# A transformer layer on eight cores: the first down stage as seven products for eight, its scales put on in the second stage

### What does this kernel compute?

```python
x = _layernorm(x + attn(x, Wq, Wk, Wv, Wo))      # x: (2, 4096, 2048)
Wg = (gate_w - 128.0) * gate_scale[:, None]      # (8192, 2048), 8-bit values held as int32
Wu = (up_w   - 128.0) * up_scale[:, None]
Wd = (down_w - 128.0) * down_scale[:, None]      # (2048, 8192)
h  = silu(x @ Wg.T) * (x @ Wu.T)
x  = _layernorm(x + h @ Wd.T)
```

### What was edited?

The first down stage becomes, for each of two halves of the outputs, seven sets of 64 matmuls over sums of quarters of h and of Wd (16-bit floats). Its results are stored without scale or residual. Quarters of h and sums of activations that are overwritten go out to HBM and come back. The second down stage adds its banks to these stored results, then multiplies by the column scale, then adds the residual (times the row's 1/std) from a tile read for it. The row's mean term is left off, as a constant per row does not change the layer norm. h is scaled by one number worked out from the scales, and the column scale is multiplied by its inverse.

```diff
+    ya = nc.dram_tensor("ya", [NQT, 128, D], F32)
+    hs = nc.dram_tensor("hs", [2, 128, 8192], F16)
+    yts = nc.dram_tensor("yts", [3, 128, 4096], F16)
+    Rs = [at(f"Rs{i}", 512, F32, o + 11904 + 2048 * i) for i in range(2)]
+    ORD = ("m1", "m2", "m6", "m3", "m7", "m5", "m4")
...
 # TensorE
+            def seven(i):
+                for name in ORD:
+                    dready(i, name)
+                    h = H[dict(m1=0, m2=1, m6=0, m3=1, m7=0, m5=2, m4=3)[name]]
+                    w = W[role(i)[dict(m1=0, m2=1, m6=0, m3=3, m7=2, m5=3, m4=1)[name]]]
+                    for j in range(4):
+                        dfree(i, name, j)
+                        for k in range(16):
+                            a = 512 * (k % 4)
+                            mm = t.matmul(dbank(i, name, j), h[k // 4][:, a + 128 * j:a + 128 * j + 128],
+                                          w[k // 4][:, a:a + 512], start=(k == 0), stop=(k == 15))
+                        mm.then_inc(pe_d, 1)
...
-            down(0, 4, HP - 1)
+            seven(0)
+            seven(1)
             for p in range(HP, NP):
                 pair(p)
-            down(4, 8, NP - 1)
+            down()
...
 # VectorE: sums (128x2048 f16, four a name) and evictions (128x512 f32)
+            def seven(i):
+                if i == 0:
+                    hs1()
+                wt3(i)
+                hs2(i)
+                wt2(i)
+                for j in range(4):
+                    e2(i, j)
+                hs4(i)
+                for j in range(3):
+                    e6(i, j)
+                hs3(i)
+                e6(i, 3)
+                wt4(i)
+                for j in range(3):
+                    e3(i, j)
+                wt1(i)
+                e3(i, 3)
+                for j in range(4):
+                    e7(i, j)
+                for j in range(4):
+                    e5(i, j)
+                if i == 1:
+                    for m in range(2):
+                        cen2(HP, m)
+                for j in range(4):
+                    e4(i, j)
...
             def evac(d, j, b):
                 v.wait_ge(pe_dt, 8 * d + j + 1)
-                if 8 * d + j >= 2:
-                    v.wait_ge(ve_da, 8 * d + j - 1)
-                v.tensor_tensor(tmp[j % 2][:, :], bank(j), dsc[:, 512 * b:512 * b + 512],
-                                ALU.mult).then_inc(ve_dx, 1)
+                v.wait_ge(ld_sy[b], 128)
+                sl = Sy[j][:, 512 * b:512 * b + 512]
+                v.tensor_tensor(sl, sl, bank(j), ALU.add).then_inc(ve_dx, 1)
+            def scale(d, j, b):
...
+                v.tensor_tensor(sl, sl, dsc[:, 512 * b:512 * b + 512], ALU.mult).then_inc(ve_ds, 1)
+            def resid(d, j, b):
+                r = 8 * d + j
+                v.wait_ge(ve_ds, r + 1)
+                v.wait_ge(ld_rs[r % 2], 16 + 16 * (r // 2 + 1))
+                sl = Sy[j][:, 512 * b:512 * b + 512]
+                v.scalar_tensor_tensor(sl, Rs[r % 2][:, :], rs1[j][:, :], sl, ALU.mult, ALU.add).then_inc(ve_da, 1)
...
                     evac(d, 0, b)
-                    for j in range(1, 8):
+                    evac(d, 1, b)
+                    scale(d, 0, b)
+                    for j in range(2, 8):
                         evac(d, j, b)
-                        accum(d, j - 1, b)
-                        if j == 4 and nxt < end:
+                        scale(d, j - 1, b)
+                        resid(d, j - 2, b)
+                        if j == 4 and nxt < NW:
...
 # GpSimd: weight tiles of the second half, around the stores of results
+            for i in range(2):
+                for e in range(4):
+                    acc(i, e)
+                g.wait_ge(ve_sum, sumd(i, "wt1", 3))
+                if i == 0:
+                    wlq(1, 0)
...
+                g.wait_ge(pe_d, pd(i, "m4", 3))
+                if i == 0:
+                    wlq(1, 2)
+                for e in range(12, 16):
+                    acc(i, e)
...
 # SyncE, second stage
             for b in range(4):
                 for j in range(NQT):
                     sy.dma_start(Sy[j][:, 512 * b:512 * b + 512],
-                                 y1s[j, :, 512 * b:512 * b + 512]).then_inc(ld_sy[b], 16)
+                                 ya[j, :, 512 * b:512 * b + 512]).then_inc(ld_sy[b], 16)
+                if b == 0:
+                    for r in range(2):
+                        sy.dma_start(Rs[r][:, :], y1s[r, :, 0:512]).then_inc(ld_rs[r], 16)
+            for r in range(2, 32):
+                sy.wait_ge(ve_da, r - 1)
+                sy.dma_start(Rs[r % 2][:, :], y1s[r % 8, :, 512 * (r // 8):512 * (r // 8) + 512]).then_inc(ld_rs[r % 2], 16)
```

More of the change, by code:

```diff
@@ L31 @@
 FIN = 12
+KF = 2.0 ** -23
 NIT = HQ * NQT
@@ L150, in build_nc @@
         ld_tr = [sem(f"ld_tr{i}") for i in range(NQT)]
+        ld_pt = [sem(f"ld_pt{i}") for i in range(8)]
         ld_gu = [sem(f"ld_gu{i}") for i in range(8)]
@@ L222, in wpos @@
             return 8 * b + j
[L225 to L228, removed]
+        stages = [(b, list(range(8, 13))) for b in range(4)]
+        slabs = [(d, b, s) for d, (b, ss) in enumerate(stages) for s in ss]
+        first_slab = [min(w for w, x in enumerate(slabs) if x[0] == d) for d in range(4)]
+        CA = 4
         NW = len(slabs)
@@ L445, in pair, with dfree @@
                     product(p, 12 + m, cmb[cslot(p, Q4, m)], yC[:, 4096:8192])
-            def down(lo, hi, q):
-                for d in range(lo, hi):
-                    _, b, ss = stages[d]
+            def dfree(i, name, j):
+                if name in ("m1", "m2") and i == 0:
+                    y = (6 if name == "m1" else 10) + j
+                    reader = (ac_a, ve_b, ve_u2, ve_u3, ve_c21, ve_c22, ve_c12)[y // 2]
+                    t.wait_ge(reader, 2 * (HP - 1) + y % 2 + 1)
+                elif name == "m1":
+                    t.wait_ge(ve_ev, evd(i - 1, "m5", j))
+                elif name == "m2":
+                    t.wait_ge(ve_ev, evd(i - 1, "m4", j))
+                else:
+                    prev = ORD[ORD.index(name) - 2]
+                    if prev == "m1":
+                        t.wait_ge(ac_u, 4 * i + j + 1)
+                    else:
+                        t.wait_ge(ve_ev, evd(i, prev, j))
@@ L451, in down @@
+            def down():
+                q = NP - 1
+                for d in range(4):
+                    _, ss = stages[d]
                     for n, s in enumerate(ss):
                         w = first_slab[d] + n
-                        t.wait_ge(ve_cd, w + 1)
-                        if d == lo:
-                            t.wait_ge(ve_h, 4 * (q - HP) + 4 + 8 * (s - 8 * lo // 4) + 8)
+                        t.wait_ge(ve_cd, CA + w + 1)
+                        if d == 0:
+                            t.wait_ge(ve_h, 4 * HP + 8 * (s - 8) + 8)
@@ L805, in hpair @@
                     cen_wd(slab + 1)
+                if p == HP - 1:
+                    v.wait_ge(ld_w[0], 16 + 64)
+                    for g in range(4):
+                        v.tensor_scalar(W[0][g][:, :], W[0][g][:, :], -128.0, None, ALU.add).then_inc(ve_cd, 1)
                 c12(p, 0)
@@ L851, in first_pair, with hs1, hs2 @@
                     sum4(1, m)
+            def hs1():
+                v.wait_ge(ve_h, 4 * HP)
+                for g in range(4):
+                    v.tensor_tensor(H[2][g][:, :], H[2][g][:, :], H[3][g][:, :], ALU.add).then_inc(ve_sum, 1)
+            def hs2(i):
+                v.wait_ge(pe_d, pd(i, "m1", 3))
+                v.wait_ge(ve_sum, sumd(0, "hs1", 3))
+                if i == 0:
+                    v.wait_ge(st_h, 256 + 128)
+                for g in range(4):
+                    v.tensor_tensor(H[0][g][:, :], H[2][g][:, :], H[0][g][:, :], ALU.subtract).then_inc(ve_sum, 1)
@@ new lines, in hs4, with hs3 @@
+            def hs4(i):
+                v.wait_ge(pe_d, pd(i, "m2", 3))
+                for g in range(4):
+                    v.wait_ge(ve_sum, sumd(i, "hs2", g))
+                    v.tensor_tensor(H[1][g][:, :], H[1][g][:, :], H[0][g][:, :], ALU.subtract).then_inc(ve_sum, 1)
+            def hs3(i):
+                v.wait_ge(pe_d, pd(i, "m6", 3))
+                for g in range(4):
+                    v.tensor_tensor(H[0][g][:, :], H[3][g][:, :], H[0][g][:, :], ALU.subtract).then_inc(ve_sum, 1)
@@ new lines, in wt3, with wt2 @@
+            def wt3(i):
+                _, _, b12, b22 = role(i)
+                v.wait_ge(ld_w[b12], 16 + 64 * (i + 1))
+                v.wait_ge(ld_w[b22], 16 + 64 * (i + 1))
+                for g in range(4):
+                    v.tensor_tensor(W[b12][g][:, :], W[b22][g][:, :], W[b12][g][:, :], ALU.subtract).then_inc(ve_sum, 1)
+            def wt2(i):
+                b11, _, b12, _ = role(i)
+                v.wait_ge(pe_d, pd(i, "m1", 3))
+                for g in range(4):
+                    v.wait_ge(ve_sum, sumd(i, "wt3", g))
```

(146 more changed lines are left out.)

303 lines of the change are left out of this document (225 added, 78 removed).

### What does the profiler show before the change?

One profiled execution on the slowest core, in us unless ns is written; L12 is line 12 of the kernel. 1 busy time (PEld: TensorE's weight loads), 2 busy tenths in 40 slices (PEclk: granted clock), 3 DMA queues, 4 the chain that ended last, 5 costly groups with the idle time before them and its releaser, 6 DMA issues.

```text
span 1658.2 us, 24445 instructions; the slowest of 8 cores (1650.9 to 1658.2 us)
## 1 busy us (share of the span) xinstructions
PE 1609.3 (97%) x7500; PEld 732.0 (44%) x7580; DVE 978.6 (59%) x1761; ACT 447.6 (27%) x661; POOL 292.4 (18%) x463
## 2 busy tenths in 40 slices
PE   7999999998899999999999999999999999999997
PEld 2444444443344444444444444444444444444443
DVE  1227777654787777777613331777777777344555
ACT  1026666402433233323211011332332332000022
POOL 6014445530101010010000000001010101011143
PEclk9999999999999999999999999999999999999999
DMA  9978798777997544454558766745445445897122
GB/s 141 158 129 122 120 140 141 154 137 145 188 206 146 101 79 92 84 95 84 97 109 177 163 131 139 141 87 92 88 77 102 77 92 98 166 226 130 25 92 112
DMA packets 146446, 202.41 MB, mean 122 GB/s; under 512 B 93456, under 2 KB 95760, under 8 KB 145296
## 3 DMA queue, kind: packets, MB, share of 16 engines
q0 software_dynamic: 41152, 136.33, 47.7%
q1 hardware_dynamic: 103440, 55.86, 15.1%
q10 hardware_dynamic: 1728, 8.65, 1.5%
HBM read 282.59 MB, written 25.17 MB: 186 GB/s over the span
## 4 chain that ended last, share of the span: by engine, by line
PE 87%; DMA 5%; issue 3%; DVE 2%; POOL 1%; SPq 1%; DVEq 0%; ACT 0%; POOLq 0%; ACTq 0%
PE ps L400 46%; PE ps L470 22%; PE ps L497 5%; PE ps L312 3%; PE ps L359 3%; DMA xo<-x_own 2%; PE ps L295 2%; DMA wo<-wo_bs 2%; DMA pT<-prb 1%; PE ps L376 1%; PE ps L259 1%; PE ps L271 1%; PE ps L283 1%; PE ps L274 1%; PE ps L334 1%
## 5 line engine op out<-in xcount | busy, mean ns | idle before, releaser
L470 PE MATMUL ps<-wd,ht 128*128 128x512 bf16 x1630 | 357.4, 379 | 2.7 <-DVE wd L560 0.9
L470 PEld LDWEIGHTS ps<-wd,ht 128*128 128x128 bf16 x1664 | 162.7, 98 | 197.3 <-issue 1.5
L400 PE MATMUL ps<-yT,cmb 128*128 128x512 f16 x1024 | 227.9, 381 | 4.3 <-DVE yT L695 4.3
L400 PE MATMUL ps<-yA,raw 128*128 128x512 f16 x1024 | 226.2, 379 | 0.0
L400 PE MATMUL ps<-yC,cmb 128*128 128x512 f16 x1024 | 226.2, 379 | 0.0
L1150 POOL DMA_DIRECT2D raw<-wg_is x64 | 34.0, 531 | 697.9 <-PE ps L400 598.4
L400 PEld LDWEIGHTS ps<-yT,cmb 128*128 128x128 f16 x1024 | 100.6, 98 | 126.6 <-issue 7.1
L400 PEld LDWEIGHTS ps<-yC,cmb 128*128 128x128 f16 x1024 | 100.2, 98 | 120.8
L400 PEld LDWEIGHTS ps<-yA,raw 128*128 128x128 f16 x1024 | 100.2, 98 | 120.8
L560 DVE TENSOR_SCALAR wd<-wd 128x2048 bf16<-128x2048 bf16 x52 | 35.5, 692 | 171.4 <-DMA wd<-wd_bs 171.4
L1007 ACT ACTIVATE raw<-raw 128x2048 f16<-128x2048 f16 x64 | 121.8, 1904 | 33.8 <-DMA raw<-wg_is 32.3
(11 more groups left out here) (121 smaller groups left out, 1776.6 us busy)
## 6 DMA issues: line engine op xcount, KB each, us to landing
raw<-wg_is POOLq DMA_DIRECT2D x64, 512.0 KB, 5.5
raw<-wu_is POOLq DMA_DIRECT2D x64, 512.0 KB, 7.5
wd<-wd_bs POOLq DMA_DIRECT2D x52, 512.0 KB, 7.0
wq<-wq_os POOLq DMA_DIRECT2D x16, 512.0 KB, 36.9
wo<-wo_bs POOLq DMA_DIRECT2D x16, 512.0 KB, 7.0
Sx<-x_res POOLq DMA_DIRECT2D x32, 256.0 KB, 6.4
ybk<-y1s SPq DMA_DIRECT2D x32, 256.0 KB, 9.7
y1s<-ybk SPq DMA_DIRECT2D x32, 256.0 KB, 5.0
```

Source lines behind the costliest of these rows:

```text
L400: mm = t.matmul(bank((14 * p + x) % 8), w[:, 128 * k:128 * k + 128], y[:, 512 * k:512 * k + 512], start=(k == 0), stop=(k == 7))
L470: mm = t.matmul(bank(j), hcols((4 * s + c) % HALF, 128 * j, 128), wd[w % 4][:, 512 * c:512 * c + 512], start=(n == 0 and c == 0), stop=(n ...
```

### What were the times without the change?

| what | value |
|---|---|
| median of three runs | 1660.29 us |
| the profiled execution | 1659.73 us |
| span in the profile, slowest core | 1658.2 us |
| TensorE busy | 1609.3 us (97%) |
| VectorE busy | 978.6 us (59%) |
| ScalarE busy | 447.6 us (27%) |
| first down stage, from the chain of waits | 819.96 to 1040.92 us |
| second down stage, from the chain of waits | 1427.74 to 1565.82 us |
| final pass on TensorE ends | 1646.13 us |
| VectorE sum, 128x1024 f16 | 686 ns, 64 of each of four kinds |
| VectorE eviction with scale, 128x512 f32 | 691 ns, 64 |
| residual tile read, first down stage | 256 KB, 9.7 us to landing (median) |
| down weight slab | 512 KB on chip, 7.0 us to landing (median) |

### What was expected?

TensorE was taken to bound both down stages; -27.8 us for fewer matmuls, +3 for late weights, +18 for a late residual tile and +6 at two later boundaries gave -0.8 us, so 1659.5 us, range 1646 to 1670.

### What happened to the run time?

Slower: a run takes 4.7% more time than it did.

The changed kernel takes 1737.3 to 1738.0 us against 1660.29 us: a ratio of 1.0466, 95% interval 1.0436 to 1.0497, 77 us slower.

A forecast was written before the change was run, and what follows sets the result against it.

The forecast's parts named there:

- 128 matmuls fewer are worth 27.8 us on TensorE: First down stage: seven products for eight leave 896 of 1024 matmuls at 0.217 us, 27.8 us less on the path.
- Late down weights of the second half cost 3 us: First down stage: second half's last weight tiles, called for when the first half's last product ends, lose 3 us.
- load, two sums and a third: First down stage, second half: last weight load and three sums in a row before product set three, 28 us.
- A late residual tile costs about 18 us once: Second down stage: third residual tile, behind 32 accumulator loads, lands some 20 us late; sixth eviction and TensorE wait 18.
- 6 us together at the two later boundaries: Second down stage: a residual load of 4 to 6 us costs 2 to 5 us at each later boundary, 6 together.
- the mechanism that it followed to the end: Second down stage: VectorE's third pass waits for residual tiles ahead of evictions that free TensorE's banks, 18 and 6 us.

### Why was the prediction wrong?

The forecast was no change, 1659.5 us with a range of 1646 to 1670; the kernel takes 1737.6. **The main cause: transfers that the change adds, or calls for in bursts, arrive late at four places, and TensorE waits for them.** The largest growth is that of the second down stage, by its residual tiles: from 138.1 to 176.9 us as the median of the cores. On a basis with plain copies for the transposing transfers, where it took 181.1 us, it took 138.1 us without the third pass and its loads, and 141.5 us with the pass kept and the loads left out. With the four groups of transfers out (the scale maximum, the saves and reloads of h and of the sums of activations, the residual loads with their pass, and the second half's down weights) the kernel took 1638 us, 21 under the kernel before.

On the slowest core the first down stage missed its forecast by most: 24.8 us less were forecast and it grew by 9.0, so 33.8 us. Pairs 16 to 31 missed theirs by 18.5, the second down stage by 14.7 and the stretch up to pair 0 by 11.9. The steps one by one:

- *128 matmuls fewer are worth 27.8 us on TensorE.* Right. 896 matmuls at 138.1 / 640 = 0.216 us are 193.3 us, and with the four groups out the stage took 197.6 against 221.0 us, 2.7 of it a wait that was left in the first half.
- *Late down weights of the second half cost 3 us.* This is the step that failed most: 3 us were forecast for the first down stage, and TensorE waited 33.0 us in it on the slowest core. The forecast gave load, two sums and a third 28 us, and 3 more as lost; beside the 13.7 us that the sums took in a row, as forecast, that leaves some 17 us for the load. It took 37.6 us for 2 MB: the last tiles were called for at 939.29, the sums began at 976.85, and the transfer engines had been full from 900 us. The bytes are those of the kernel before, which called for a slab every 6.9 us; here sixteen tiles were called for within 39 us. That made 24.5 of the 33.0 us. The other 8.5 went in the first half, for the same kind of wait, which the forecast had no term for. Without the saves and reloads the second half's wait was still 17.5 us as the median of the cores, of 25.2 on the basis, and the first half's 2.8 of 6.2; without the weight loads as well the second half's was gone.
- *A late residual tile costs about 18 us once.* Right in mechanism and size: 17.5 + 1.2 + 1.9 = 20.6 us on the slowest core. Calling for the residual tiles ahead of the later result loads cut the longest wait from 18.8 to 5.0 us as the median of the cores, on the basis.
- *6 us together at the two later boundaries.* Too small: 5.6 and 5.5 us on the slowest core, 1.1 of it for a weight slab. A residual load took 4.5 us as the median, within the 4 to 6 of the forecast, but VectorE waited for more than one of them at each boundary.
- *Missing term: the clock.* In a long wait, with no matmul running, TensorE's granted clock stood at 0.50 to 0.51 (the 1.2 GHz level), and the matmuls behind it began there: the first eight after the 17.5 us took 3.55 us, 0.44 each where 0.216 is usual. The stretch of 10 us after the one in which they began had 1.00 again. In the second down stage that is 176.8 - 138.1 - 31.8 = 6.9 us on the slowest core, in the first 230.0 - 193.3 - 33.0 = 3.7.
- *Missing term: re-entry to the pairs.* The sums of activations are read back only when the last results are stored; TensorE waited 15.7 us in pair 16 on the slowest core, and pairs 16 to 31 took 11.8 us longer as the median of the cores. Without saves and reloads they took 386.8 us, as before.
- *Missing term: the scale maximum.* A store of one number per partition took 21.2 us to land and held up the output weights; pair 0 began 12.5 us later. With a constant in its place it began at 422.4 us on the basis, against 422.7 before.

The sum erred less in the mechanism that it followed to the end (the second stage: 24 us forecast, 38.8 measured) than in the transfers that it took at less than half their time, or not at all.

### What carries over to other kernels?

Cutting matmuls pays only while every load behind the cut is called for early enough; list each transfer that a change adds or moves, with the moment it can be called for, the moment it is needed, and what fills the transfer engines between. Down weights of the same size, called for in bursts as tiles come free, landed 17.7 us after their call instead of 7.0 (medians; 15.2 with the saves and reloads left out). A pass that waits for a load must not stand, on an engine that runs in order, ahead of the evictions that free TensorE's banks: with its loads the pass cost 43.0 us here, without them 3.4. Price a wait of TensorE above its length, since the matmuls behind it run at the lower clock for a while.

### What did the runs show of the hardware?

A store of 0.5 KB in 4-byte pieces took 21.2 us to land in the changed kernel and 20.9 on core 4 of the basis; there the transfer engines' busy share in its first full 10 us was 1.36 at 99 GB/s, against 1.04 at 169 GB/s on the same core without it. With the store and the load behind it left out pair 0 began 18.0 us earlier. Between 970 and 990 us, with no matmul running, the granted clock was 0.51 and 0.50; in the next 10 us, with matmuls again, 0.79, and then 1.00.
